# Attention squares kept in PSUM, masked from there in two instructions, with the expert weights behind the mask

## The diff under test

The squares are written back to A over the scores. The mask reads A and writes pT in two instructions, one for each half of the heads, with the mask alone in SBUF. The chunks of weights at places 0 to 3, which write A, wait for the mask instead of the squares.

```diff
@@ ScalarE, step
                 act.wait_ge(s_s_p, f + 1)
-                ins = nc.scalar.activation(pT[:].rearrange("p (l g) n -> p l (g n)", g=HG), A[:, :, 0:HG * P],
-                                           ACT.Square, bias=1.0, scale=QSCALE)
+                ins = nc.scalar.activation(A[:, :, 0:HG * P], A[:, :, 0:HG * P], ACT.Square, bias=1.0, scale=QSCALE)
@@ VectorE, step
                 dve.wait_ge(s_sq, f + 1)
-                mask = (tri if patch is None else blk)[:].unsqueeze(1).to_broadcast([P, H, P])
-                nc.vector.scalar_tensor_tensor(pT[:], pT[:], 1.0, mask, ALU.add, ALU.mult).then_inc(s_p, 1)
+                mask = (tri if patch is None else blk)[:].unsqueeze(1).to_broadcast([P, HL, P])
+                for n in range(HG):
+                    last = nc.vector.scalar_tensor_tensor(
+                        pT[:].rearrange("p (l g) n -> p l g n", g=HG)[:, :, n, :], A[:, :, n * P:(n + 1) * P], 1.0, mask,
+                        ALU.add, ALU.mult)
+                last.then_inc(s_p, 1)
@@ TensorE, gathered_step
                     if counts[place]:
                         if place < 4:
-                            pe.wait_ge(s_sq, f + 1)
+                            pe.wait_ge(s_p, f + 1)
```

## What the kernel has to compute

```python
h = concatenate([patches @ W.T + b, txt], axis=1)          # 16 x (16 + 128) tokens of 128
# attention, 8 heads of 16: features 1, q, q*q*sqrt(1/2); causal, so in effect
#   weight(n, m) = 1 + s + s*s/2 with s = q_n . k_m / 4, for m <= n
num = einsum('bhnd,bhnde->bhne', qf, cumsum(einsum('bhnd,bhne->bhnde', kf, v), axis=2))
den = einsum('bhnd,bhnd->bhn', qf, cumsum(kf, axis=2))
h = h + (num / maximum(den, 1e-5)) @ w_out
# feed-forward on layernorm(h)
s, idx = top_k(sub_scores, 8)                               # two halves of 128 keys per head
best_s, best_pos = top_k(s[..., 0, :, None] + s[..., 1, None, :], 8)
x = gelu(einsum('nd,nhkd->nhk', q_tok, w_down[indices]))
out = einsum('nhk,nhkd->nd', x * softmax(best_s), w_up[indices])
```

## Baseline

| | before |
|---|---|
| median of 3 runs | 1145.27 us (1143.77 to 1146.83) |
| profiled execution, its time | 1144.26 us |
| profiled execution, its span | 1142.5 us |
| TensorE matmul busy | 955.8 us (84%) |
| VectorE busy | 878.6 us (77%) |
| ScalarE busy | 556.9 us (49%) |
| GpSimd busy | 780.7 us (68%) |
| chain that ended last | TensorE 51%, VectorE 32%, issue 6%, ScalarE 6%, GpSimd 4% |
| mean granted TensorE clock | 0.885 |

### Its profile

How to read it: one execution, slowest core, us unless ns; L and a number is a source line. 1 busy time by engine, 2 the same in 40 slices (tenths; PEclk the granted TensorE clock), 3 DMA queues, 4 the chain that set the end, 5 groups by cost and what they waited for, 6 DMA issues and landing times.

```text
span 1142.5 us, 21024 instructions
## 1 busy us (share of the span) xinstructions
PE 955.8 (84%) x6460; PEld 736.2 (64%) x6460; DVE 878.6 (77%) x4721; ACT 556.9 (49%) x1434; POOL 780.7 (68%) x787
## 2 busy tenths in 40 slices
PE   8886757798977799977799977799987889987899
PEld 5343435587765578774668774568774668774777
DVE  2794868789888789878879887969887969778650
ACT  2113434457355557264547364557364546536570
POOL 1277777777777777776777776777776777777500
PEclk9898768599979699979789989889987789999999
DMA  2033343578744478744378754378763378774764
GB/s 95 22 106 108 102 151 107 157 242 279 251 138 128 129 248 282 247 139 142 103 236 280 240 187 139 105 238 278 243 231 88 106 230 286 230 247 123 250 201 152
DMA packets 98691, 207.48 MB, mean 182 GB/s; under 512 B 19473, under 2 KB 24338, under 8 KB 98578
## 3 DMA queue, kind: packets, MB, share of 16 engines
q0 software_dynamic: 36864, 100.71, 30.0%
q1 hardware_dynamic: 61138, 105.15, 27.4%
q10 hardware_dynamic: 576, 0.26, 0.1%
HBM read 204.87 MB, written 1.18 MB: 180 GB/s over the span
## 4 chain that ended last, share of the span: by engine, by line
PE 51%; DVE 32%; issue 6%; ACT 6%; POOL 4%; DMA 0%; DVEq 0%; ACTq 0%
PE X L1028 15%; PE ACC L981 11%; PE X L1017 7%; PE A L1002 6%; DVE stage L743 6%; DVE top_i L677 5%; DVE stage L742 4%; POOL rows L424 4%; DVE gd L754 4%; DVE top L674 3%; PE B L1090 3%; PE A L1109 3%; DVE rows L648 2%; ACT gd L477 2%; ACT rows L468 2%
## 5 line engine op out<-in xcount | busy, mean ns | idle before, releaser
L424 POOL DMA_INDIRECT rows<-in_table,idx x768 | 775.5, 1010 | 292.3 <-issue 230.9
L468 ACT ACTIVATE rows<-rows,vals 128x128 f32<-128x128 f32 x768 | 230.9, 391 | 9.5 <-DVE vals L656 9.5
L1002 PE MATMUL A<-stage 64*128 64x128 f32 x1536 | 145.0, 347 | 99.6 <-issue 63.7
L1017 PE MATMUL X<-q2Td,stage 128*128 128x128 f32 x1536 | 194.8, 284 | 20.9 <-ACT stage L487 20.9
L1017 PEld LDWEIGHTS X<-q2Td,stage 128*128 128x128 f32 x1536 | 186.5, 196 | 33.3 <-issue 30.2
L1002 PEld LDWEIGHTS A<-stage 64*128 64x128 f32 x1536 | 126.8, 245 | 119.9 <-issue 77.4
L981 PE MATMUL ACC<-rows,ident 128*128 128x512 f32 x384 | 193.0, 644 | 8.0 <-ACT rows L468 8.0
L648 DVE CUSTOM_DVE_ANT_0 rows<-rows,qin 128x128 f32<-128x128 f32 x768 | 167.0, 284 | 24.3 <-DMA rows<-in_table,idx 24.3
L477 ACT COPY gd<-A 128x512 f32<-128x512 f32 x192 | 102.8, 589 | 158.1 <-PE A L1002 155.1
L1028 PEld LDWEIGHTS X<-stage,gd 128*128 128x128 f32 x1536 | 174.8, 192 | 5.3 <-issue 5.3
L1028 PE MATMUL X<-stage,gd 128*128 128x128 f32 x1536 | 176.8, 275 | 0.0
(11 more groups left out here) (145 smaller groups left out, 793.3 us busy)
## 6 DMA issues: line engine op xcount, KB each, us to landing
stage<-in_down_t SPq DMA_DIRECT2D x192, 256.0 KB, 4.3
stage<-in_up_t SPq DMA_DIRECT2D x192, 256.0 KB, 4.1
rows<-in_table,idx POOLq DMA_INDIRECT x768
h<-in_txt SPq DMA_DIRECT2D x16, 64.0 KB
gd<-in_patches SPq DMA_DIRECT2D x1, 768.0 KB
out<-res SPq DMA_DIRECT2D x10, 64.0 KB
gd<-in_wq_ffn SPq DMA_DIRECT2D x1, 512.0 KB, 6.3
gd<-in_keys SPq DMA_DIRECT2D x1, 512.0 KB, 6.7
```

The lines of the kernel that those rows point to most:

```text
L424: nc.gpsimd.indirect_dma_start(rows[:, k, :], None, table, bass.IndirectOffsetOnAxis(ap=idx[:, j, k:k + 1], axis=0)).then_inc(s_rows[c], 16)
L468: ins = nc.scalar.activation(up, up, ACT.Copy, scale=vals[:, k:k + 1])
L1002: last = mm(A[:, 2 * (s % 2) + h, n * P:(n + 1) * P], hot_i[r, buf, n, :], hot_w[r, buf, n, :], start=True, stop=True)
L1017: last = mm(X[:, s % 2, n * P:(n + 1) * P], w[:, n, :], q2Td[:], start=True, stop=True)
```

## Forecast, written ahead of the run

It took the serial chain between VectorE and TensorE to bound the gathered steps: 3.4 plus 4.1 us, 7.5 us a group, 37.5 us for five, less a few microseconds of shrinking waits, gave 1180 us, range 1165 to 1189.

## Timing with the edit

Slower: a run takes 1.7% more time than it did.

The kernel got slower: 1163.43 us, median of 4 runs (1162.60 to 1166.03), against 1144.52 us (1142.24 to 1146.83). The ratio is 1.0169, 95% interval 1.0142 to 1.0196, about 19 us.

A forecast was written before the change was run, and what follows sets the result against it.

The forecast's parts named there:

- the mechanism: In the ten gathered steps, two weight chunks on TensorE now start after the mask, delaying the output: 37.5 us in all.
- That the output is delayed, and that the step carries the delay on: Gathered steps: VectorE idles for TensorE's attention output, ten waits, 13.5 us; output 3.4 or 4.1 us later, the rest follows.
- That squares in PSUM and a mask in two instructions cost about nothing: Squares and mask: same element counts, 1,024 per partition for the mask, one more instruction; about nothing for both.
- These 8.6 us of chunks and output run at a granted clock of 0.50: TensorE behind the mask: two chunks at 2.08 us each, then the output's 4.4 us, priced at half clock.
- Second steps: Second gathered step of each group: chunks run from 560.62 to 564.8, output near 569.3, 4.1 us later.
- The step that served as the model: First gathered step priced: mask ends at 500.13, output moves from 505.38 to 508.7, 3.4 us later.
- The rival that was named: TensorE's gap moves the clock's fall; full clock: 4.3 us, about 1139 us; chances 0.02 faster, 0.03 within 0.3%.

## Afterwards

### Why the prediction was wrong: the mechanism held, the size was half

The forecast was 1180 us, with 37.5 us lost in the ten gathered steps, two in each of five groups. The kernel took 1163.4 us, and these steps lost 21.5 us.

**The main cause.** In each gathered step two chunks of expert weights now wait for the mask, so on TensorE they stand between the mask and the attention's output, and VectorE runs out of other work before that output is there. The wait of VectorE for the output grew from 13.5 to 34.1 us (in the gathered steps from 6.8 to 27.9 us), and the kernel from 1144.5 to 1163.4 us. With the chunks put behind the mask in the kernel before, and the squares and the mask left as they were, the kernel took 1161.1 us and the same wait was 34.0 us.

**That the output is delayed, and that the step carries the delay on: right for nine of the ten gathered steps.** In these the output came later, and what VectorE lost stayed lost. But the reading under it, ten waits of VectorE for the output before the change, one for each gathered step, was wrong: two of the ten were in the patch steps (6.4 us of 13.5) and one in a dense step (0.3 us). In three gathered steps VectorE did not wait at all, so there a delay of the output does not reach it at once; one of them lost nothing.

**That squares in PSUM and a mask in two instructions cost about nothing: borne out within the noise.** The square took 1,008 ns for 1,023, the mask 1.27 us for 1.21. The order alone has a ratio of 1.0148 (1.0122 to 1.0174), the whole change 1.0169 (1.0142 to 1.0196), so nothing beyond the order can be told from noise.

**The step that failed: "These 8.6 us of chunks and output run at a granted clock of 0.50".** It took the granted clock behind the change to be half throughout, and so counted 4.16 us for the two chunks and 4.4 us for the output behind the mask. From it came 3.4 us for each group's first gathered step and 4.1 us for its second, 37.5 us in all. Measured from the mask's start to VectorE's normalized output, the ten steps lost 21.5 us:

- Second steps: forecast 5 times 4.1, 20.5 us; measured 9.4 us. The half clock had been read from the kernel before, where in the second step of the third group it was at 0.52 from 555.8 to 580 us. In the changed kernel TensorE stands idle for 8.76 us ahead of the chunks in place of 3.94, the clock falls inside that gap and is back at 0.98 by the time the output runs. The chunks take 3.7 us (567.25 to 570.97) in place of 4.16, the output 2.5 us (to 573.48) in place of 4.4. Those 2.3 us are the difference between the 4.1 us forecast for this step and its 1.8 us.
- First steps of groups 2 to 5: forecast 13.6 us, measured 12.4 us. In two the output ran at half clock as forecast (10.0 us from the mask's start), in two at full clock (7.5 and 7.6 us). The step that served as the model, 6.9 us before, was also the slowest of the four; the others took 5.1 to 5.4 us.
- First step of the first group: forecast 3.4 us, measured none. There VectorE waits 8.29 us for gathered rows in the same stretch (8.30 us before), and the output is ready in time.

**The rival that was named, and put aside too soon.** It said that the gap moves the fall of the clock, that chunks and output at full clock would take 4.3 us, and the kernel then about 1139 us. That happened in part. When the gap in the changed kernel was filled with extra matmuls, so that the clock stayed at 1.00, chunks and output took 4.4 us in each gathered step behind the first and the kernel 1144.1 us, ratio 1.0004 (0.9994 to 1.0014) to the kernel before. It was not 1139 us: the stretch from mask to output then took 6.2 us, and the rival, too, had been priced by two of the slower steps (6.9 and 6.3 us before), while four others had taken 5.0 to 5.4 us. With the gap filled only partly, 4.84 us of it left in the second steps, the changed kernel took 1159.6 us. So the order is the cause, and the clock behind the gap sets its price. The Trainium skill (TensorE: Matmul & The Clock Gate, "HAM oscillation — how this bites in real kernels") describes bursts of matmuls that start at half clock because TensorE waited ahead of them. The trace agrees: the granted clock was 0.50 when the chunks began after 8.76 us of idling, and 1.00 when the gap was filled.

**The range.** Its lower end was 1165 us, 1.6 us above the measurement. With 21.5 us in place of 37.5 for the ten steps it would have held the time.

### What to carry to other kernels

Work that is moved behind a wait costs its length only where another engine stands idle for what comes after it: find that engine's wait in the profile first, look at each wait behind a total (here three of ten belonged to other steps), and price every instance of the step, not one. Where TensorE's gap changes, do not carry over the clock that the old schedule had behind its gap: price the matmuls at both levels and let the range hold both. A gap that cannot be closed may be filled with cheap matmuls into columns that are overwritten later. Here that took back all of a 19 us loss when the whole gap was filled and about 4 us when half of it was, and it gained nothing in the kernel that did not have the longer gap.

### What the runs showed of the hardware that had not been expected

A longer idle gap can leave the matmuls behind it faster: in the second gathered step of the third group the output's matmuls took 3.44 us where TensorE had idled 3.94 us ahead of the chunks, and 1.85 us where it had idled 8.76 us. In the first case the granted clock was 1.00 until the chunks began and 0.52 on average for 24 us from there; in the second it was 0.50 while the chunks ran and 0.98 behind them. One and the same step also differs between groups within one execution: the stretch of the first gathered step took 7.5 us in the second group and 10.0 us in the third. And 165 extra matmuls of 112 columns, put into the gap in that second step of the third group, filled 8.28 us, 50 ns each; from the normalized output of the step ahead to that of this step it took 60.1 us with them and 61.7 us without.
